# A two-layer graph network on one core: Pool's product in the closing steps waits for the denominators, its bias additions for the last weights

### What is the reference?

```
h = x @ W
a_s, a_d = h @ att_src, h @ att_dst
e = leaky_relu(a_s[src] + a_d[dst], 0.2)          # edges and one self loop per node
e = exp(e - segment_max(e, dst)[dst])
denom = segment_sum(e, dst)
out = segment_sum(h[src] * (e / (denom[dst] + 1e-16))[:, None], dst) + bias
x = layernorm(x + out)
```

### Which lines change?

Pool waits for all the steps of the last `soften` before its first bias addition, and for `s_den` in place of `s_self` before the product of each step. In `closing`, `ri` and `nm` of the step five back move from the end of the call to its front: `ri` behind `own` and ahead of the statistics, `nm` ahead of `den`.

```diff
                     pool.wait_ge(s_bias, 16)
+                    pool.wait_ge(s_soft, SOFT * TILES)
                     for s in range(STEPS):
                         here = xbs[s]
                         pool.wait_ge(s_xin[s % LANES], 16 * (s // LANES + 1))
...
                         pool.wait_ge(s_hin[s % 3], 16 * (s // 3 + 1))
-                        pool.wait_ge(s_self, s + 1)
+                        pool.wait_ge(s_den, s + 1)
                         after(pool, s_o, s - 3)
...
                         s, q = divmod(j, STEP)
-                        if s < STEPS and q < 3:
-                            at = slice(s * STEP, (s + 1) * STEP)
-                            if q == 0:
-                                (own of step s)
-                            elif q == 1:
-                                (den of step s)
-                            else:
-                                (inv of step s)
+                        mine = slice(s * STEP, (s + 1) * STEP)
+                        old = s - 5
+                        at = slice(old * STEP, (old + 1) * STEP)
+                        if s < STEPS and q == 0:
+                            (own of step s)
+                        if 0 <= old < STEPS and q == 0:
+                            dve.wait_ge(s_rt, old + 1)
+                            nc.vector.reciprocal(ri[:, at], rt[:, at]).then_inc(s_ri, 1)
+                        if 0 <= old < STEPS and q == 1:
+                            dve.wait_ge(s_ri, old + 1)
+                            nc.vector.scalar_tensor_tensor(out=nm[:, at], in0=mv[:, at, 0], scalar=-1.0, in1=ri[:, at],
+                                                           op0=ALU.mult, op1=ALU.mult).then_inc(s_nm, 1)
+                        if s < STEPS and q == 1:
+                            (den of step s)
+                        if s < STEPS and q == 2:
+                            (inv of step s)
                         k, v = j - 3 * STEP, j - 3 * STEP - 1
...
-                        s -= 5
-                        if 0 <= s < STEPS and q < 2:
-                            at = slice(s * STEP, (s + 1) * STEP)
-                            if q == 0:
-                                (ri of step s)
-                            else:
-                                (nm of step s)
```

More of the change, by code:

```diff
@@ L2170, in closing @@
                         s, q = divmod(j, STEP)
-                        if s < STEPS and q < 3:
-                            at = slice(s * STEP, (s + 1) * STEP)
-                            if q == 0:
[L2174 to L2177, removed]
-                            elif q == 1:
[L2179 to L2182, removed]
-                            else:
-                                dve.wait_ge(s_den, s + 1)
-                                nc.vector.reciprocal(inv[:, at], den[:, at]).then_inc(s_inv, 1)
+                        mine = slice(s * STEP, (s + 1) * STEP)
@@ new lines, in closing @@
+                        old = s - 5
+                        at = slice(old * STEP, (old + 1) * STEP)
+                        if s < STEPS and q == 0:
+                            dve.wait_ge(s_acc, min(GL, DONE + j + 1))
+                            nc.vector.scalar_tensor_tensor(out=own[:, mine], in0=hist[:, mine], scalar=0.0,
+                                                           in1=by_block[:, mine, D + 1], op0=ALU.is_equal, op1=ALU.max
+                                                           ).then_inc(s_self, 1)
@@ new lines, in closing @@
+                        if s < STEPS and q == 1:
+                            dve.wait_ge(s_self, s + 1)
+                            nc.vector.scalar_tensor_tensor(out=den[:, mine], in0=own[:, mine], scalar=1e-16,
+                                                           in1=by_block[:, mine, D], op0=ALU.add, op1=ALU.add
+                                                           ).then_inc(s_den, 1)
+                        if s < STEPS and q == 2:
+                            dve.wait_ge(s_den, s + 1)
+                            nc.vector.reciprocal(inv[:, mine], den[:, mine]).then_inc(s_inv, 1)
@@ L2194, in closing @@
                             nc.vector.bn_aggr(mv[:, v, :], stats[:, v // STEP % 2, v % STEP, :]).then_inc(s_ag, 1)
-                        s -= 5
-                        if 0 <= s < STEPS and q < 2:
-                            at = slice(s * STEP, (s + 1) * STEP)
-                            if q == 0:
-                                dve.wait_ge(s_rt, s + 1)
-                                nc.vector.reciprocal(ri[:, at], rt[:, at]).then_inc(s_ri, 1)
-                            else:
-                                dve.wait_ge(s_ri, s + 1)
-                                nc.vector.scalar_tensor_tensor(out=nm[:, at], in0=mv[:, at, 0], scalar=-1.0, in1=ri[:, at],
-                                                               op0=ALU.mult, op1=ALU.mult).then_inc(s_nm, 1)
                     nc.vector.memset(cmax[:, :, :], -HUGE)
```

### Where does the old version spend its time?

One profiled execution on the slowest core, in us unless ns is written; L12 is line 12 of the kernel. 1 busy time (PEld: TensorE's weight loads), 2 busy tenths in 40 slices (PEclk: granted clock), 3 DMA queues, 4 the chain that ended last, 5 costly groups with the idle time before them and its releaser, 6 DMA issues.

```text
span 8289.9 us, 168885 instructions
## 1 busy us (share of the span) xinstructions
PE 4792.9 (58%) x16160; PEld 3611.1 (44%) x16161; DVE 5189.0 (63%) x19010; ACT 1206.3 (15%) x3996; POOL 6119.8 (74%) x6415
## 2 busy tenths in 40 slices
PE   3374766765665666676615645645645654654655
PEld 3253554444444444454504434534434433443444
DVE  7668787687587587564625645645545655654668
ACT  2000000000000000000403113113213212212324
POOL 6757777777777777777677777777777777777774
PEclk6565655555655555565755555555555555555555
DMA  4212222222222222222422222222222222222232
GB/s 139 57 44 57 56 57 55 56 57 55 56 56 55 56 54 55 55 55 55 114 48 56 56 57 56 56 57 56 56 57 56 56 57 56 56 57 56 56 71 71
DMA packets 377960, 496.23 MB, mean 60 GB/s; under 512 B 145213, under 2 KB 275774, under 8 KB 376858
## 3 DMA queue, kind: packets, MB, share of 16 engines
q0 software_dynamic: 201696, 410.15, 21.3%
q1 hardware_dynamic: 142328, 68.72, 3.2%
q10 hardware_dynamic: 33090, 9.64, 0.5%
HBM read 456.75 MB, written 31.19 MB: 59 GB/s over the span
## 4 chain that ended last, share of the span: by engine, by line
issue 19%; PE 9%; ACT 8%; DVE 5%; POOL 3%; DVEq 3%; DMA 2%; SPq 1%; POOLq 0%; ACTq 0%
PE ps_a L1867 8%; ACT ring L1739 7%; POOL ring L1680 3%; DMA ring<-hx,gidx 2%; DVE oh L2120 2%; DVEq L2132 1%; DVE acc L2127 1%; SPq L1617 1%; DVEq L2127 1%; SPq L1613 0%; PE ps_r L1788 0%; DVEq L2158 0%; PE ps_s L1792 0%; DVE rv L2091 0%; DVE pm L2076 0%
## 5 line engine op out<-in xcount | busy, mean ns | idle before, releaser
L613 POOL DMA_INDIRECT ring<-yt,gidx x3028 | 2896.8, 957 | 981.1 <-issue 503.4
L1680 POOL DMA_INDIRECT ring<-hx,gidx x3077 | 2912.4, 946 | 941.5 <-issue 727.0
L1284 PE MATMUL ps_bank<-ring,oh 128*128 x7980 | 2309.8, 437 | 1068.6 <-DVE y L1015 472.4
L1284 PEld LDWEIGHTS ps_bank<-ring,oh 128*128 128x128 f32 x7980 | 1755.4, 287 | 1621.0 <-issue 1568.3
L1867 PE MATMUL ps_a<-ring,oh 128*128 x6444 | 1991.9, 488 | 360.9 <-DVE oh L2120 226.0
L1867 PEld LDWEIGHTS ps_a<-ring,oh 128*128 128x128 f32 x6444 | 1586.2, 307 | 766.7 <-issue 592.7
L1015 DVE TENSOR_TENSOR y<-y,ps_bank 128x128 f32 x3990 | 1146.3, 287 | 766.1 <-PE ps_bank L1284 674.6
L1008 DVE TENSOR_SCALAR oh<-iota_row,dloc 128x128 f32<-128x128 f32 x3990 | 1232.9, 311 | 253.5 <-PE ps_bank L1284 157.0
L2127 DVE SCALAR_TENSOR_TENSOR acc<-acc,fade,ps_a 128x130 f32 x3152 | 1102.9, 350 | 152.0 <-PE ps_a L1867 18.1
L2120 DVE TENSOR_SCALAR oh<-iota_row,dloc 128x128 f32<-128x128 f32 x3222 | 996.7, 309 | 272.9 <-PE ps_a L1867 207.4
L1739 ACT ACTIVATE ring<-ring,wcol 128x129 f32<-128x129 f32 x3125 | 918.3, 390 | 0.8
(11 more groups left out here) (287 smaller groups left out, 2188.9 us busy)
## 6 DMA issues: line engine op xcount, KB each, us to landing
ring<-yt SPq DMA_DIRECT2D x6208, 0.5 KB
ring<-yt ACTq DMA_DIRECT2D x6208, 0.5 KB
ring<-hx SPq DMA_DIRECT2D x6144, 0.5 KB
ring<-hx,gidx POOLq DMA_INDIRECT x3077
ring<-yt,gidx POOLq DMA_INDIRECT x3028
hx<-ring SPq DMA_DIRECT2D x25, 260.0 KB, 3.8
ring<-hx SPq DMA_DIRECT2D x25, 260.0 KB, 3.2
yt<-y SPq DMA_DIRECT2D x25, 256.0 KB, 2.4
```

Of the source, the lines that this page charges most:

```text
L613: pool.indirect_dma_start(ring[:, c % RING0, :], None, yt, bass.IndirectOffsetOnAxis(gidx[:, k % 2, at:at + 1], 0)).then_inc(s_get[c % LAN ...
L1284: pe.matmul(ps_a[u % BUF0][:, :], oh[:, u % BUF0, :], ring[:, bass.ds(slot, 1), :].rearrange("p o f -> p (o f)"), start=True, stop=True).t ...
L1680: pool.indirect_dma_start(ring[:, (c + OFF) % RING, :], None, hx, bass.IndirectOffsetOnAxis(gidx[:, t % 2, r:r + 1], 0)).then_inc(s_gath[n ...
```

### What were the times without the change?

| what | us |
|---|---|
| median of three runs (8288.1 to 8294.38) | 8289.37 |
| the profiled execution's own time | 8291.65 |
| its span | 8289.9 |
| busy: POOL, DVE, PE, ACT | 6119.8, 5189.0, 4792.9, 1206.3 |
| one matching, L2120, mean over the kernel | 0.309 |
| 16 pairs with Pool idle, start to start of their first matchings (8112.22, 8123.22) | 11.0 |
| from one product of Pool (L1702) to the next, 8174.57 to 8220.17 and 8237.73 to 8261.02 | 5.65 (one 5.82, one 5.86) and 5.82 |
| product, sum and total on Pool in the step at 8180 | 1.04, 1.17, 1.09 |
| in the same steps on ACT: weighing of four blocks, root | 1.28, 0.28 |
| the same weights (L2057 to L2115) of a tile with Pool at its gathers, 7021.6 to 7031.4 | 9.8 |
| last weighing, last end | 8273.11, 8289.9 |

### What was expected?

Where the change acts, the prediction took VectorE (DVE) and Pool taking turns as the limit. Its terms: 8289.4 - 12 (steps) - 1 (first steps) + 2 (end) - 2 (bias additions) = 8276.4; stated 8277 us, range 8269 to 8284.

### Did it help?

| kernel | median us | runs | range |
|---|---|---|---|
| before | 8290.05 | 20 | 8285.89 to 8294.38 |
| after | 8277.47 | 20 | 8271.65 to 8281.35 |

A forecast was written before the change was run, and what follows sets the result against it.

The forecast's parts named there:

- both large inputs in SBUF: Closing steps: a DVE operation with such inputs does not finish while one of Pool's 128x512 operations runs; matching 0.99 us against 0.31.
- A step takes 5.1 us in place of 5.65 to 5.82: Closing steps of four blocks: 3.35 us of Pool, 1.6 of DVE work and ri's wait; 12 us saved over about 19 steps.
- The 0.15 us that ri was to wait for the root: Closing steps: ri, ahead of the statistics, waits some 0.15 us for the root, raising a step from 4.95 to 5.1.
- So den and nm run free: Closing steps: den (1.01 us) and nm (0.84), put ahead of Pool's product, are no longer caught; three matchings are instead.
- 1 more in the first ones: First closing steps: 1 us falls away there, besides the 12 us of about 19 steps.
- At the end the last weighing comes about 2 us later: End of the kernel: the last product waits for ri and den, which costs about 2 us.
- Net gain 2: Bias additions: 10.4 us come back in the last weights, 7.5 and a little more are lost on matchings; 2 us gained.
- The way to a slower kernel: Closing steps: the loop from product back to den closes later, 6.0 us a step, 8299 us; chance of slower 0.04.

### Why was the prediction right, and where it was not?

**Main cause.** In the closing steps VectorE (DVE) and Pool exclude each other: a matching (DVE's one-hot matrix), or one of its small operations own, den and nm, that begins while a 128x512 operation of Pool runs doesn't end before that has ended, while statistics, accumulations from PSUM and reciprocals pass. Pool has three such operations in a step of four pairs (product, sum and total), 3.3 us almost back to back. In the kernel before they began behind own and met one matching, den and nm (the next matching ended 0.2 us after them); the step's other work came after them, with Pool idle for 2.3 us, and a step took 5.65 us. Released by den, one pair later, the same three operations have three matchings end under them, with the accumulations and statistics that go between, and a step takes 5.00 us. The wait for den in place of own, alone and with DVE's order as it was, made the kernel 13.4 us faster (8289.63 to 8276.19), with steps of 4.90 us; the whole change made it 12.6 us faster, 8277.47 us against a forecast of 8277.

That the time saved is waiting inside DVE's instructions can be added up. With Pool idle a matching takes 0.25 us in these steps, own 0.17, den 0.16 and nm 0.14. What they take beyond that, from the seventh product to the tenth, with DVE's idle time, is the waiting in the table. What is left of the step is 3.3 to 3.4 us in every kernel, so the change and its parts act through this waiting. Beside it stand the matchings that end while Pool's three operations run, a count made after the runs; it goes the same way, but doesn't tell the last two rows apart:

| kernel | matchings under Pool | waiting in a step, us | a step, us |
|---|---|---|---|
| before | 1 | 2.3 | 5.65 |
| only DVE's order changed | 2 | 2.1 | 5.52 |
| product released by inv | 2 | 2.1 | 5.52 |
| both, as in the change | 3 | 1.6 | 5.00 |
| product released by den, old order | 3 | 1.6 | 4.90 |

What decides whether DVE's operation waits is which of the two began first. In the seven traces, from the first product on, all 488 matchings, own, den and nm that began behind a running operation of Pool with 0.2 us or more of it left took at least 0.19 us longer than with Pool idle. All 69 that began ahead of Pool's next operation, by less than their own length, kept that length to within 0.05 us. Starts in the last 0.2 us of an operation are left out of the 488, as there some waited and some didn't. Two such lines of the kernel before:

```profile
8152.15 0.27 DVE L2120 TENSOR_SCALAR oh<-iota_row,dloc 128x128 f32<-128x128 f32 x1
8152.17 1.14 POOL L1702 TENSOR_TENSOR ring<-ring 128x512 f32<-128x512 f32 x1 [0.69 <-DVE ring L2175]
```

Here the matching is ahead by 0.02 us and keeps its length, and it is Pool's product that takes 1.14 us in place of 1.04. The prediction had put the held operations down to "both large inputs in SBUF"; that was wrong in the words, as the matching reads one large input (iota_row) and a column of scalars, and own, den and nm only 128x4 values.

The Trainium skill, page "SBUF — State Buffer", section "Who interferes with whom", says that a DVE instruction with two SBUF inputs contends with a GpSimd instruction that reads SBUF, and that the order of issue decides who is held. The traces agree: den, with both inputs in SBUF, took 1.01 us begun behind Pool's sum and 0.16 with Pool idle, and the order of the starts decided in every case counted above. Accumulations with one operand in PSUM took 0.34 us either way.

**"A step takes 5.1 us in place of 5.65 to 5.82" was right.** It took 5.00 and later 5.13. The 0.15 us that ri was to wait for the root is hardly there: the root ended at 8172.46 and ri began at 8172.50, behind own at 8172.39. From product to product over all 24 intervals, 10.8 us fell away.

**"So den and nm run free" gave a part of the credit to nm, which has none.** That was the step that failed, though not in the sum: I had the change's reordering of DVE's small columns as part of the gain. Den running free is part of it: 0.16 us in place of 1.01, and that by the later release alone. With nm left where it was, it takes 1.01 us, but that wait is taken from the matching behind it, which goes through in 0.27 us, having begun ahead of Pool's sum, where in the kernel after the matching in this place takes 1.05. Ahead of the product, nm and ri are work between the end of the total and the next product, a stretch that Pool can't cover. From total to product it took 2.75 us with the new order (8175.91 to 8178.66) and 2.63 with the old (8177.66 to 8180.29). So the reordering made a step 0.1 us longer, and the stretch from the first product to the last 2.0 us longer than with the wait for den alone (119.56 against 117.54).

**The "1 more in the first ones", that is in the first steps, did not come.** From the first product to the seventh it took 28.8 us before and 28.7 after. The wait for the function table of the root (its load took 1.28 us) now holds ri ahead of DVE's statistics and matchings, 1.36 us idle, and the step in which it falls takes 6.61 us, against 6.40 before.

**"At the end the last weighing comes about 2 us later" was right relative to den, and not 2 us in the total.** From den of step 23 to the last weighing it was 5.38 us before and 7.15 after, 1.8 more. But den itself had come 0.9 us behind its product and is now 0.3 ahead of it. From the product of step 23, the last but one, to the end it is 23.07 before and 23.65 after, 0.6 us more. A cost was left out as well: the first product, which now waits for den, comes 1.3 us later (68.00 us behind the weights' last instruction in place of 66.68, with both closing parts and no wait of the bias additions). In that kernel the 17 steps from the seventh product to the twenty-fourth gave 11.6 us, against a forecast of 12. The gain forecast for the closing part, 12 + 1 - 2 = 11 us, against the 10.5 of that kernel, is therefore met in part by luck: 11.6 + 0 - 0.5 at the end - 1.3 at the first product is 9.8, and 0.7 more lies in the last weights, which this kernel left as they were.

**"Net gain 2" of the bias additions was right in kind and near in size.** With this wait alone the weights fell from 20.2 to 9.4 us and the pairs behind them took 8.0 us more; 7.5 and a little more were forecast. Net 2.8 to 2.9 us. The medians of that kernel, 8286.27 against 8289.63, don't settle it by themselves, as the interval of the ratio holds 1; the stretches of the trace do. The work was not taken away, only shifted from DVE operations in a chain (15 of them held) to matchings.

**The way to a slower kernel**, a loop from product over sum, weighing, root and ri back to den that would make a step 6.0 us, does not bind with the wait on den. One pair later, with the product released by inv, the gain was gone (8299.27 against 8298.12), but the loop had the smaller part in it: ri stood idle for 0.18 us in the earlier steps and not at all in the later ones, while own was held for 0.5 us, later for 0.7, and two matchings for 1.4 together.

### What carries over to other kernels?

Where two engines exclude each other, the length of the shared stretch is set less by how many operations are held than by how much passing work lies between the held ones: shift the start of one engine's block until it covers the most of the other's, and try the neighbouring places, as one pair later still lost all of it here. To judge a variant, add up what like instructions take beyond their undisturbed length, over a whole step. An operation held just in front of another one of the same kind may cost nothing, as the second can begin before the other engine's next operation, so judge by the stretch and not by the long instruction. Moving a block of such work from one stretch to another brings only the difference of what it holds up in the two, 2.8 of 10.8 us here.

### What did the runs show of the hardware that I had not expected?

- Two DVE operations that both need what Pool holds, one right behind the other, were not held by one Pool operation each. The second went through in 0.27 us (a matching behind nm, 0.14 us ahead of the sum) and in 0.15 us (den behind nm, 0.02 us ahead of the total). Released by the end of one operation of Pool, DVE began its next before Pool did. The sum then began 1.14 us after the product's start, against 1.12 in the kernel after.
- In the back-to-back bias additions of the kernel before it was the other way round: the additions began at 8063.23, 8064.40 and 8065.50, and three DVE operations in a row began behind them, at 8063.59, 8064.51 and 8065.61, and took 1.00, 1.17 and 1.04 us.
- What can be held is not told by size. A DVE product of single elements took 1.04 us beside the bias additions (L2110, at 8070.25) and 0.15 us without them. A reciprocal of 128x4 took 0.14 us in the midst of Pool's product (8180.30), and statistics 0.28 us in the midst of its total in the kernel after (8176.22).
